# Window attention: four buffers for the neighbour vectors made three units ahead, and one head block copied by VectorE instead of DMA

**Profile.** How to read it: one execution, slowest core, us unless ns; L and a number is a source line. 1 busy time by engine, 2 the same in 40 slices (tenths; PEclk the granted TensorE clock), 3 DMA queues, 4 the chain that set the end, 5 groups by cost and what they waited for, 6 DMA issues and landing times. The chain is left out here.

```text
span 2394.6 us, 135738 instructions
## 1 busy us (share of the span) xinstructions
PE 1339.6 (56%) x62417; PEld 1011.8 (42%) x62417; DVE 1181.2 (49%) x2801; ACT 658.8 (28%) x1244; POOL 781.6 (33%) x608
## 2 busy tenths in 40 slices
PE   4000755555555556555374666666666666612599
PEld 3000324444444445445223555555555555502244
DVE  6997744344444444444564454444544544545210
ACT  6100112222222222222122443444444444300100
POOL 2000014444444444444002444444444444325000
PEclk8555876767766776677796888888888888855799
DMA  6001423333333333333342333333333333242100
GB/s 215 20 0 23 101 75 79 88 86 86 83 92 87 86 88 81 95 79 90 84 91 66 85 89 82 94 86 84 92 81 92 89 82 86 59 139 57 36 0 18
DMA packets 130838, 188.27 MB, mean 79 GB/s; under 512 B 26000, under 2 KB 117616, under 8 KB 130736
## 3 DMA queue, kind: packets, MB, share of 16 engines
q1 hardware_dynamic: 127424, 173.55, 30.7%
q0 software_dynamic: 2896, 13.11, 1.7%
q10 hardware_dynamic: 416, 0.46, 0.1%
HBM read 49.72 MB, written 7.41 MB: 24 GB/s over the span
## 5 line engine op out<-in xcount | busy, mean ns | idle before, releaser
L945 DVE COPY apart_points<-vectors 128x960 f16<-128x960 f16 x176 | 210.4, 1196 | 836.9 <-POOL vectors L671 747.1
L671 POOL TENSOR_TENSOR vectors<-sorted_rows,centre 128x960 f16<-128x960 f32 x176 | 333.0, 1892 | 883.8 <-DMA twice<-vectors 856.5
L850 PE MATMUL ps_mapped<-w_near,twice 128*30 128x32 f16 (+1 forms) x22528 | 283.9, 204 | 392.4 <-DMA twice<-vectors 378.2
L768 ACT ACTIVATE mapped<-ps_mapped 128x512 f32<-128x512 f32 x528 | 302.7, 590 | 645.1 <-PE ps_mapped L850 645.0
L850 PEld LDWEIGHTS ps_mapped<-w_near,twice 128*30 128x30 f16 x22528 | 240.5, 105 | 423.2 <-issue 232.4
L740 POOL TENSOR_TENSOR probs<-exps,point_inv 128x480 f32<-128x480 f32 x352 | 377.9, 1095 | 18.5 <-DVE point_inv L995 18.5
L860 PE MATMUL ps_probsT<-ident,probs 128*128 128x128 f32 x1408 | 236.8, 308 | 82.8 <-POOL probs L740 66.9
L883 PE MATMUL outs<-probsT,mapped 128*32 128x30 f32 x16896 | 255.7, 216 | 4.4 <-issue 3.5
L837 PE MATMUL scores<-by_head,apart_points 128*30 128x40 f16 x16896 | 183.4, 195 | 127.0 <-DMA by_head<-vectors 113.8
L883 PEld LDWEIGHTS outs<-probsT,mapped 128*32 128x32 f32 x16896 | 235.2, 130 | 37.4 <-issue 29.9
L837 PEld LDWEIGHTS scores<-by_head,apart_points 128*30 128x30 f16 x16896 | 162.6, 100 | 157.0 <-issue 143.1
(11 more groups left out here) (242 smaller groups left out, 1454.5 us busy)
## 6 DMA issues: line engine op xcount, KB each, us to landing
twice<-vectors SPq DMA_DIRECT2D x704, 120.0 KB, 2.3
by_head<-vectors SPq DMA_DIRECT2D x704, 60.0 KB, 2.0
ordered<-orders_scratch SPq DMA_DIRECT2D x32, 512.0 KB, 8.1
centre<-feats_scratch SPq DMA_DIRECT2D x128, 64.0 KB
mixed<-feats_scratch SPq DMA_DIRECT2D x4, 1024.0 KB, 11.7
raw<-in_L_ffn_down_wq POOLq DMA_DIRECT2D x4, 896.0 KB, 4.8
raw<-in_L_ffn_gate_wq POOLq DMA_DIRECT2D x4, 768.0 KB, 6.8
raw<-in_L_ffn_up_wq POOLq DMA_DIRECT2D x4, 768.0 KB, 5.1
```

Of the source, the lines that this page charges most:

```text
L671: ins = eng.tensor_tensor(vectors[:, n % VSLOTS].rearrange("p (s c j) -> p s c j", s=STRIPS, j=WIN), rows, mids, ALU.subtract)
L768: sc.activation(mapped[:, n % 2, k * PER_MAP:(k + 1) * PER_MAP, :], ps_mapped[k % 2][:].rearrange("p (b o) -> p b o", o=O), ACT.Copy).then ...
L850: ins = mm(ps_mapped[k % 2][32 * h:32 * h + BLK, i * O:(i + 1) * O], twice[:, slot, h // 2, points], w_near[:, h, :], start=True, stop=Tru ...
L945: vec.tensor_copy(apart[:, at:at + UNIT * BLK].rearrange("p (c j) -> p c j", j=BLK)[:, :, 0:WIN], vectors[:, n % VSLOTS].rearrange("p (c j ...
```

**Starting point.**

| what | value |
| --- | --- |
| median of 3 runs | 2397.47 us (2397.2 to 2401.23) |
| profiled execution | 2396.77 us, span 2394.6 us |
| PE busy | 1339.6 us (56%) |
| DVE busy | 1181.2 us (49%) |
| POOL busy | 781.6 us (33%) |
| ACT busy | 658.8 us (28%) |
| POOL before L671 | 883.8 us idle, ended mostly by DMA twice<-vectors (856.5 us) |
| DVE before L945 | 836.9 us idle, ended mostly by POOL vectors (747.1 us) |
| DMA issue, by_head<-vectors | x704, 60.0 KB each, 2.0 us from issue to landing |
| DMA issue, twice<-vectors | x704, 120.0 KB each, 2.3 us from issue to landing |

**Reference program.**

```python
for inds in inds_list:                       # four sort orders, windows of k = 10
    neigh = gather(feats, inds)
    gf = jnp.concatenate([jnp.broadcast_to(center, (B, N, k, C)), neigh - center], axis=-1)
    per_method.append(gf)
allf = jnp.stack(per_method, axis=-1)[..., perm]
x16 = allf.reshape(B * N, k, total).astype(jnp.float16).astype(jnp.float32)
qh = x16.reshape(B * N, k, nheads, headdim)
scores = jnp.einsum('bihd,bjhd->bhij', qh, qh) / np.float32(np.sqrt(headdim))
attn = jax.nn.softmax(scores, axis=-1)
out = jnp.einsum('bhij,bjhd->bihd', attn, qh).reshape(B * N, k, total)
fused = out @ W_lin.T + b_lin
```

**Change tried.**

`vectors` gets four buffers instead of two, `apart_points` stays at two, and GpSimd makes vectors three units ahead instead of two, without its wait for the `apart_points` copy of unit m (the wait now stands in `make_vectors`, for the unit that last used the buffer). Head 0 of `by_head` (partitions 0 to 31) is copied by VectorE just before its copy into `apart_points`, and SyncE issues three DMAs per unit for `by_head` instead of four; the counts that TensorE waits for follow.

```diff
--- before.py
+++ after.py
@@ -41,7 +41,8 @@
 NUNITS = PAIRS * UNITS
 GROUPS = STRIPS * 2 * HEADS
 BLK = TRI * WIN
-VSLOTS, HSLOTS, TSLOTS = 2, 2, 2
+VSLOTS, ASLOTS, HSLOTS, TSLOTS = 4, 2, 2, 2
+AHEAD = 3
 HALF_ROW = STRIP + WIN
 SW = 2 * HALF_ROW
 ROWS_TAIL = 16
@@ -653,7 +654,7 @@
             return min(POINTS, STRIP - (n % UNITS) * POINTS)
 
         def apart_at(n, point):
-            return (n % VSLOTS) * APART + point * BLK + 2 * WIN
+            return (n % ASLOTS) * APART + point * BLK + 2 * WIN
 
         def make_vectors(engine, eng, n):
             pair, u = divmod(n, UNITS)
@@ -667,6 +668,7 @@
             if n >= VSLOTS:
                 before = n - VSLOTS
                 engine.wait_ge(scores_ready, before + 1)
+                engine.wait_ge(apart_ready, 2 * (before + 1))
                 engine.wait_ge(twice_in[before % TSLOTS], 64 * (before // TSLOTS + 1))
             ins = eng.tensor_tensor(vectors[:, n % VSLOTS].rearrange("p (s c j) -> p s c j", s=STRIPS, j=WIN),
                                     rows, mids, ALU.subtract)
@@ -698,7 +700,7 @@
                 sp.wait_ge(vectors_ready, n + 1)
                 if n >= HSLOTS:
                     sp.wait_ge(scores_ready, n - HSLOTS + 1)
-                for h in range(HEADS):
+                for h in range(1, HEADS):
                     rows = slice(32 * h, 32 * h + 32)
                     sp.dma_start(by_head[rows, n % HSLOTS, h, :], vectors[rows, n % VSLOTS, :])\
                         .then_inc(by_head_in[n % HSLOTS], 16)
@@ -732,7 +734,7 @@
             gp.memset(probs[:], 0.0).then_inc(probs_zeroed, 1)
             pool.wait_ge(centre_padded, 1)
             pool.wait_ge(first_ready, 1)
-            for n in range(2):
+            for n in range(AHEAD):
                 make_vectors(pool, gp, n)
 
             def normalise(n, half):
@@ -744,9 +746,8 @@
 
             pool.wait_ge(probs_zeroed, 1)
             for m in range(NUNITS):
-                if m + 2 < NUNITS:
-                    pool.wait_ge(apart_ready, m + 1)
-                    make_vectors(pool, gp, m + 2)
+                if m + AHEAD < NUNITS:
+                    make_vectors(pool, gp, m + AHEAD)
                 pool.wait_ge(inv_ready, m + 1)
                 if m >= 2:
                     pool.wait_ge(probs_turned, 2 * (m - 1))
@@ -827,7 +828,7 @@
                 pe.wait_ge(by_head_in[slot], loads)
                 if shifted_before is not None:
                     pe.wait_ge(shifted_ready, shifted_before)
-                pe.wait_ge(apart_ready, apart_count)
+                pe.wait_ge(apart_ready, apart_count * 2)
                 for group in range(STRIPS * 2):
                     for q in range(TRI):
                         for sub in range(4):
@@ -894,7 +895,7 @@
                 if map_ahead and MAPS == 4:
                     make_map(1 - slot, 0, (half + (slot + 1)) * 64, n * MAPS + (MAPS - 1))
                 if scores_ahead:
-                    make_scores(slot, (half + 2) * 64, n + 1, n + 3)
+                    make_scores(slot, (half + 2) * 48, n + 1, n + 3)
                 if map_ahead:
                     for k in ((1, 2) if MAPS == 4 else (0, 1)):
                         make_map(1 - slot, k, (half + (slot + 1)) * 64, n * MAPS + (MAPS + k - 1))
@@ -909,10 +910,10 @@
                     weigh(slot, range(SUBS)).then_inc(outs_ready, 1)
 
             pe.wait_ge(w_ready, 1)
-            make_scores(0, 64, None, 1)
+            make_scores(0, 48, None, 1)
             for k in range(MAPS // 2):
                 make_map(0, k, 64, k - 1 if k >= 2 else None)
-            make_scores(1, 64, None, 2)
+            make_scores(1, 48, None, 2)
             for k in range(MAPS // 2, MAPS):
                 make_map(0, k, 64, k - 1 if k >= 2 else None)
 
@@ -941,6 +942,7 @@
 
             def set_apart(n):
                 dve.wait_ge(vectors_ready, n + 1)
+                vec.tensor_copy(by_head[0:32, n % HSLOTS, 0, :], vectors[0:32, n % VSLOTS, :]).then_inc(apart_ready, 1)
                 at = apart_at(n, 0)
                 vec.tensor_copy(apart[:, at:at + UNIT * BLK].rearrange("p (c j) -> p c j", j=BLK)[:, :, 0:WIN],
                                 vectors[:, n % VSLOTS].rearrange("p (c j) -> p c j", j=WIN)).then_inc(apart_ready, 1)
...
-  nc.sbuf_tensor("apart_points", [P, VSLOTS * APART], F16) as apart
+  nc.sbuf_tensor("apart_points", [P, ASLOTS * APART], F16) as apart
...
```

More of the change, by code:

```diff
@@ L1585, in program @@
         setup_constants(nc, g)
-        with nc.sbuf_tensor("vectors", [P, VSLOTS, UNIT * WIN], F16) as vectors,              nc.sbuf_tensor("apart_points", [P, VSLOTS * APART], F16) as apart,              nc.sbuf_tensor("by_head", [P, HSLOTS, HEADS, UNIT * WIN], F16) as by_head,              nc.sbuf_tensor("twice", [P, TSLOTS, 2, UNIT * WIN], F16) as twice,              nc.sbuf_tensor("w_undo", [P, 1], F32) as w_undo,              nc.sbuf_tensor("b_scaled", [P, 1], F32) as b_scaled,              nc.sbuf_tensor("zeros", [P, 512], F16) as zeros:
+        with nc.sbuf_tensor("vectors", [P, VSLOTS, UNIT * WIN], F16) as vectors,              nc.sbuf_tensor("apart_points", [P, ASLOTS * APART], F16) as apart,              nc.sbuf_tensor("by_head", [P, HSLOTS, HEADS, UNIT * WIN], F16) as by_head,              nc.sbuf_tensor("twice", [P, TSLOTS, 2, UNIT * WIN], F16) as twice,              nc.sbuf_tensor("w_undo", [P, 1], F32) as w_undo,              nc.sbuf_tensor("b_scaled", [P, 1], F32) as b_scaled,              nc.sbuf_tensor("zeros", [P, 512], F16) as zeros:
             g["w_undo"], g["b_scaled"] = w_undo, b_scaled
```

**Forecast.** A ring of waits bounds the attention layers, then TensorE: gains of 264 us and 255 us, less about 40 us, leave 480 us off 2397, so 1917 us, 8 times in 10 between 1810 and 2060 us.

**Effect.** New time over old: 0.758, so faster.

The changed kernel takes 1817.03 us (median of 4 runs, 1815.75 to 1821.6) against 2397.36 us before: a ratio of 0.758, 95% interval 0.7565 to 0.7595. The profiled execution took 1815.75 us, with a span of 1814.0 us.

The account below looks back on a forecast made before the run.

Parts of the forecast that it names:

- ring of waits: Both attention layers: GpSimd's vectors, SyncE's eight transfers and the last landing hold a unit at 9.1 us; four buffers open it.
- SyncE's issuing: Transfer issues in the attention layers: falls from 4.96 us a unit to 4.3 and stays under the next limit.
- added copy on VectorE: Contiguous copy of 960 elements: 0.35 us a unit, bringing VectorE to about 4.3 and 5.1 us; costs nothing by itself.
- TensorE as the new limit: Attention layers after the change: TensorE's 5.2 and 5.8 us plus handovers give about 6.1 and 6.8 us a unit.
- granted clock: TensorE in the attention layers: 0.70 and 0.82, may rise when it waits less, shaving some time; no size given.
- handovers: Between scores, softmax, normalising and transposes: add 0.8 to 1 us a unit to TensorE's busy time.
- A unit before: Attention layers of the old kernel: 9.1 us a unit in layer 0 and 9.7 in layer 1, 88 units each.
- 40 us: Taken off the gain for starts, eight pair boundaries with centre loads, and GpSimd and VectorE slowing each other.
- The rival: Second ring over scores, softmax and normalising keeps 9.1 us a unit, copy included: 2460 us; chance of slower 0.03.

**Why the prediction was right, and where it missed.**

**Direction and range.** Forecast were 1917 us, in a range of 1810 to 2060; measured were 1817. The forecast gain of 480 us was 100 us short.

**The main cause was named rightly.** A ring of waits held every unit: GpSimd makes the vectors, SyncE issues eight transfers, the last one lands, and only then may GpSimd overwrite one of the two buffers. In the kernel before it waited 883.8 us ahead of this subtraction, and with four buffers 17.8 us. The buffers and the distance of three units alone, with the first head's block still sent by DMA, took the kernel from 2396 to 1850 us: 546 of the 580 us. The size of the ring was right as well: with two buffers, taking one issue of 0.61 us out of it by the VectorE copy gave 2290.2 us, 105.6 us less, where one issue times 176 units is 107.

**The second half of the change was undervalued.** The prediction held that SyncE's issuing "falls by one of eight to 4.3 us and stays under the next limit". It was 4.5 us, or 5.0 with the loads of the centres, and it did stay under, but the prediction did not see that without the VectorE copy it would be the next limit: eight issues take 5.13 us a unit, and the loads add 5.23 us every eleventh unit, 5.6 us together, and with the head sent by DMA layer 0 took just 5.60 us a unit, with 6.9 us of waits left in the queue over 470 us. With the copy it takes 5.39 us. The copy is worth about 33 us on top of the buffers (1850 to 1817): 18 us in layer 0, and 14 in layer 1, where the cause was not traced.

**That the added copy on VectorE "costs nothing by itself" does not hold in layer 0.** The copy took 0.39 us, near the estimate of 0.35. But with four buffers and no copy the spaced copy into `apart_points` begins just ahead of GpSimd's normalising and takes 403 ns; with the copy in front of it, it begins inside and takes 1228 ns. Together VectorE's work rose from 4.0 us a unit (326.50 of 460 us, 5.60 a unit) to 5.2 on the engine that then set the pace. The copy paid all the same, since it relieved SyncE.

**The step that missed: TensorE as the new limit at 6.1 and 6.8 us a unit.** The units took 5.39 and 5.85 us, for three reasons.

- TensorE's busy time was read at the granted clock of a waiting engine, 0.71 inside layer 0. With less waiting the clock was granted at 0.99, and busy time fell from 5.2 to 4.7 us a unit in layer 0 (87% of 5.39 us), less than in proportion to the clock. The prediction mentioned the clock and put no number to it. In layer 1, where it rose from 0.86 to 0.98, 5.9 went to 5.6 us (95% of 5.85 us); the 5.8 us of the prediction came from a stretch that reached 119 us past the layer's last scores.
- The handovers, put at 0.8 to 1 us a unit, are 0.27 us in layer 1 (5.85 less 5.58). There the limit is TensorE as forecast.
- In layer 0 the limit is VectorE, busy for 97% of the time, 5.2 us a unit where 4.3 were forecast. The excess is the size of one instruction's wait: the cast of 96 centres per partition took 1330 ns instead of 199 beside GpSimd's subtraction. Written as a reduction over an axis of length one it took 241 ns in the same place, VectorE's share fell to 85% (349.56 of 410 us, 4.3 us a unit, as forecast), layer 0 became 29 us shorter and the kernel took 1789 us. Of the 1.1 us that VectorE lost, a unit gained only 0.33 us, as SyncE's 5.0 us and TensorE's 4.7 us a unit were close behind.

**Two smaller terms, and some luck.** A unit before was taken as 9.1 and 9.7 us, from stretches wider than the layers; from first to last scores it is 8.95 and 8.97. Over 88 units in each layer that overstated the gain by about 77 us, 64 of them in layer 1, and hid half of the roughly 146 us by which the new limit was set too high. That the forecast came as near as 100 us is owed in part to this; with the right units before it would have been 1994 us, still inside the range. And 40 us were taken off for starts, pair boundaries and the two engines slowing each other. The last is real, as the 28 us between the cast and the reduction show (1817 to 1789), but the two layers' 581 us are the whole difference, and nothing had to come off them.

**The rival, a second ring at 9.1 us a unit with the added copy in it (2460 us), is refuted** by the run with two buffers and the copy: the copy took 1.19 us there and still the kernel became faster by 105.6 us.

What the cast met is what the Trainium skill describes in "SBUF — State Buffer", section "Who interferes with whom": a VectorE copy or cast that uses both of its port pairs and a GpSimd instruction exclude each other for the whole instruction, and whichever comes second waits, while a `tensor_reduce` never does on this chip. The trace agrees: 1330 ns for the cast, ending 0.06 us after the subtraction, and 241 ns for the reduction.

**What to carry to other kernels.**

When every engine is half idle, follow one buffer from its write to the wait that frees it, and add up what stands between, queue issues included: with k buffers that ring spans k - 1 units here, and the second added buffer is worth far less than the first (557 of 580 us came with three buffers, two units ahead and the copy). Divide by the number of units only a stretch that lies inside the layer. Before naming the next limit, take every queue and engine per unit with its rare work included (the centre loads made SyncE's 5.1 us into 5.6), and read TensorE's time at the clock it will be granted once it is fed. Engines that were kept apart by a ring will overlap once it is open, so look for VectorE copies and casts that will then stand beside GpSimd.

**What the runs showed of the hardware that was not expected.**

- A VectorE copy or cast from SBUF to SBUF that starts inside a GpSimd instruction shows the wait as busy time. The cast took 1330 ns instead of 199, and 80 of 83 ended 0.06 to 0.08 us after GpSimd's subtraction; the copy of 960 elements on 128 partitions into spaced places 1228 ns instead of 403; the copy of head 0 on 32 partitions 1189 ns instead of 391. So the 1196 ns of the spaced copy in the kernel before were mostly waiting: in its timeline it ran from 902.72 to 903.92, beside the normalising that began at 902.64.
- The order decides. A VectorE copy that began 0.16 us ahead of GpSimd's normalising took its short time (403 ns for the spaced copy in the kernel with four buffers and no copy of head 0), and where a second one followed (the spaced copy behind the copy of head 0), that one was long. Adding the 0.39 us copy of head 0 ahead of the spaced copy thus cost VectorE 0.39 + 0.83 us a unit. That GpSimd's instruction is what the spaced copy waits for was read from the traces and not tried by itself; for the cast, the reduction in its place showed that the form of the instruction decides.
- An issue of SyncE costs about 0.62 us whether it moves 60 or 120 KB (2.46 and 2.53 us for four), and with the ring open and eight issues a unit this was the limit of layer 0 by itself.
